# A routed feed-forward kernel: weight casts put ahead of the last shared gates, x copied by another engine, and the last two batches combined half on VectorE and half on TensorE

**Profiler page.** How to read it: one execution, slowest core, us unless ns; L and a number is a source line. 1 busy time by engine, 2 the same in 40 slices (tenths; PEclk the granted TensorE clock), 3 DMA queues, 4 the chain that set the end, 5 groups by cost and what they waited for, 6 DMA issues and landing times.

```text
span 113.2 us, 2194 instructions
## 1 busy us (share of the span) xinstructions
PE 104.1 (92%) x608; PEld 88.2 (78%) x608; DVE 68.0 (60%) x220; ACT 52.2 (46%) x131; POOL 47.7 (42%) x63
## 2 busy tenths in 40 slices
PE   6997998499999978999999999999999999999870
PEld 4776887466688856677889998999999997888650
DVE  1034864546999079878877775684754533123991
ACT  4044673762660295366655753456556545102200
POOL 5280078872777200005653345335535536703610
PEclk9999999959999999999999999999999999999999
DMA  2897999996988446431232424231021120029935
GB/s 36 247 309 240 349 362 360 372 393 174 228 254 274 185 142 188 125 110 60 93 133 73 143 84 136 88 128 54 5 93 40 52 92 0 0 23 381 376 122 210
DMA packets 16736, 19.07 MB, mean 168 GB/s; under 512 B 2338, under 2 KB 13718, under 8 KB 16726
## 3 DMA queue, kind: packets, MB, share of 16 engines
q1 hardware_dynamic: 13302, 12.62, 36.3%
q0 software_dynamic: 1984, 4.46, 11.2%
q10 hardware_dynamic: 1440, 1.86, 4.9%
HBM read 12.64 MB, written 7.21 MB: 175 GB/s over the span
## 4 chain that ended last, share of the span: by engine, by line
PE 60%; ACT 8%; DVE 7%; another core or an unknown queue 7%; issue 6%; DMA 5%; POOL 3%; POOLq 1%; DVEq 0%; ACTq 0%
PE bank L858 42%; PE bank L870 6%; DVE x_area L815 5%; PE bank L1027 4%; PE bank L992 4%; ACT w_all L494 4%; DMA y_area<-_out_by_choice_and_token 3%; ACT cond_area L462 2%; DMA _out_by_choice_and_token<-y_area,dest 2%; ACT hT_area L443 1%; PE bank L885 1%; PE bank L888 1%; POOL _out_by_choice_and_token L412 1%; POOLq L289 1%
## 5 line engine op out<-in xcount | busy, mean ns | idle before, releaser
L412 POOL DMA_INDIRECT _out_by_choice_and_token<-y_area,dest x23 | 23.6, 1025 | 38.0 <-DVE y_area L771 26.3
L858 PE MATMUL bank<-w_all,hsT_hi 128*128 x72 | 21.6, 342 | 0.0
L396 POOL DMA_INDIRECT rows_by_expert<-h_area,slot x16 | 15.7, 978 | 12.8 <-DVE slot L634 8.7
L858 PE MATMUL bank<-hT_area,sh_area 128*128 128x512 f32 (+1 forms) x72 | 18.6, 418 | 0.0
L858 PEld LDWEIGHTS bank<-hT_area,sh_area 128*128 128x128 f32 (+1 forms) x72 | 13.4, 190 | 4.1 <-DVE sh_area L552 0.3
L858 PEld LDWEIGHTS bank<-w_all,hsT_hi 128*128 128x128 f32 x72 | 13.0, 188 | 0.0
L765 DVE TENSOR_TENSOR y_area<-y_area,bank 128x176 f32<-128x176 f32 x23 | 7.7, 336 | 7.3 <-issue 4.2
L509 ACT ACTIVATE y_area<-bank 128x176 f32<-128x176 f32 x23 | 7.3, 317 | 10.2 <-PE bank L858 8.3
L552 DVE TENSOR_TENSOR hsT_lo<-bank,hsT_hi 128x256 fp32r<-128x256 f32 x18 | 7.6, 423 | 6.7 <-ACT hsT_hi L505 5.5
L858 PE MATMUL bank<-w_all,hsT_lo 128*128 x36 | 11.5, 320 | 0.0
L858 PE MATMUL bank<-sh_raw,gated 128*128 128x256 f32 (+1 forms) x48 | 10.8, 380 | 0.6 <-DVE gated L567 0.6
(11 more groups left out here) (130 smaller groups left out, 200.3 us busy)
## 6 DMA issues: line engine op xcount, KB each, us to landing
h_area<-rows_by_expert SPq DMA_DIRECT2D x23, 128.0 KB, 2.0
raw<-in_L_ffn_rw_dram SPq DMA_DIRECT2D x16, 176.0 KB
raw<-in_L_ffn_rw_dram SPq DMA_DIRECT2D x2, 704.0 KB
rows_by_expert<-x_area SPq DMA_DIRECT2D x8, 128.0 KB
y_area<-_out_by_choice_and_token SPq DMA_DIRECT2D x4, 256.0 KB, 4.6
y_area<-_out_by_choice_and_token ACTq DMA_DIRECT2D x4, 256.0 KB, 5.0
out_dram<-x_area SPq DMA_DIRECT2D x3, 256.0 KB, 2.0
sh_raw<-in_L_ffn_sw_dram SPq DMA_DIRECT2D x2, 352.0 KB, 4.2
```

The lines of the kernel that those rows point to most:

```text
L396: nc.gpsimd.indirect_dma_start(out=rows_dram, out_offset=bass.IndirectOffsetOnAxis(ap=slot[:, i, t:t + 1], axis=0), in_=h_sb[:, t, :], in_ ...
L412: nc.gpsimd.indirect_dma_start(out=y_dram, out_offset=bass.IndirectOffsetOnAxis(ap=dest[:, j:j + 1], axis=0), in_=y_sb[j % NBY], in_offset ...
L858: last = nc.tensor.matmul(dst, w, v, start=start and n == 0, stop=stop and n == len(operands) - 1)
```

**Starting point.**

| | us |
|---|---|
| three runs | 114.95, 115.42, 117.10; median 115.42 |
| the profiled execution | 114.82, of which the span of its instructions 113.2 |
| busy in it | PE 104.1 (92%), DVE 68.0 (60%), ACT 52.2 (46%), POOL 47.7 (42%) |
| granted clock of TensorE, mean | 0.985 of full speed |

**Computes.**

```python
h = einsum('bsi,bio->bso', x, W[id]) + b[id][:, None, :]      # one of 16 matrices for each batch
xf = h.reshape(1024, 256)
y = (silu(xf @ sw1) * (xf @ sw3)) @ sw2                       # shared expert, 352 wide
weights, indices = top_k(softmax(xf @ gate_w), 2)             # 8 experts, two chosen for each token
for e in range(8):
    y = y + cw[:, e:e+1] * ((silu(xf @ rw1[e]) * (xf @ rw3[e])) @ rw2[e])   # 176 wide; cw: the weights
return x + y.reshape(x.shape)
```

**Change tried.**

1. POOL makes `expert_no` before the identity's AFFINE_SELECT and before it starts batch 2's matrix load.
2. DVE copies x of batch 0, ACT that of batch 1; before, it was the other way round. DVE's copy stands ahead of `biasT`, which stood ahead of the copy.
3. ACT rounds experts 0 and 1 after the Silu of group 0, 2 and 3 after group 1, and 4 to 7 after group 2. The Silus of groups 3, 4 and 5 then follow one another.
4. DVE makes `at_tile` and the low parts of experts 0 and 1 ahead of the gates of groups 3, 4 and 5.
5. PE runs `shared_down(0, 0)` and `turn_rows(0)` ahead of `table()`.
6. Batches 2 and 3: ACT's copies, POOL's adds, their buffers and two of six diagonals are gone. PE writes the shared results of these batches to banks 0 to 3, after the last tile's results have left them. In each of the two batches DVE adds the shared half 0 to x and weighs it with two instructions; in half 1 PE adds the two diagonal products onto the shared half in PSUM, and DVE adds the sum to x.

The core of the diff:

```diff
+            nc.gpsimd.iota(expert_no[:, :], pattern=[[0, 1]], base=0, channel_multiplier=1).then_inc(expert_no_ready, 1)
             pool.wait_ge(ident_ready, 1)
...
             condition_in(pool, nc.gpsimd, 2)
-            nc.gpsimd.iota(expert_no[:, :], pattern=[[0, 1]], base=0, channel_multiplier=1).then_inc(expert_no_ready, 1)
...
-            for b in range(BH, B):
-                pool.wait_ge(acc_sb_ready, b - BH + 1)
-                x_row = x_sb[:, b].rearrange("p j d -> p (j d)")
-                nc.gpsimd.tensor_tensor(x_row, acc_sb[b - BH][:, :], x_row, ALU.add).then_inc(late_base_ready, 1)
...
-            xT_of(0)
+            xT_of(1)
...
                 shared_silu(g)
-                if 1 <= g <= E // 2:
-                    w13_hi_of(2 * g - 2)
-                    w13_hi_of(2 * g - 1)
+                if g < 2:
+                    w13_hi_of(2 * g)
+                    w13_hi_of(2 * g + 1)
+                if g == 2:
+                    for e in range(4, E):
+                        w13_hi_of(e)
...
-            for b in range(BH, B):
-                act.wait_ge(acc_ready, JS * (b + 1))
-                nc.scalar.copy(acc_sb[b - BH][:, :], acc_ps[b]).then_inc(acc_sb_ready, 1)
...
+            dve.wait_ge(xT_ready, 1)
+            nc.vector.tensor_copy(xT_f32[0], xT_ps[0][:, :]).then_inc(xT_f32_ready[0], 1)
             dve.wait_ge(bias_ps_ready, 1)
...
-            shared_gate(3)
             after("tile")
...
-            shared_gate(4)
             w13_lo_of(0)
             w13_lo_of(1)
+            shared_gate(3)
+            shared_gate(4)
             shared_gate(5)
...
                         weigh(b, i, j)
+                base_of(B - 1 - b, 0, 2 * JS + 1 + b)

             for b in range(BH, B):
-                dve.wait_ge(late_base_ready, b - BH + 1)
-                for j in range(JS):
-                    if b == B - 1 and j == 0:
-                        dve.wait_ge(y_in[b], 16 * TOPK)
-                        for i in range(TOPK):
-                            weigh(b, i, j)
-                        continue
-                    dve.wait_ge(weighed_ready, min(JS * (b - BH) + j + 1, JS + 1))
-                    nc.vector.tensor_tensor(x_sb[:, b, j, :], weighed_ps[b - BH][j], x_sb[:, b, j, :], ALU.add) \
-                        .then_inc(out_ready, 1)
+                dve.wait_ge(y_in[b], 16 * TOPK)
+                dve.wait_ge(base_ready, JS + 3)
+                for i in range(TOPK):
+                    weigh(b, i, 0)
+                dve.wait_ge(weighed_ready, b - BH + 1)
+                nc.vector.tensor_tensor(x_sb[:, b, 1, :], y_acc[b][1], x_sb[:, b, 1, :], ALU.add).then_inc(out_ready, 1)
...
-            table()
             shared_down(0, 0)
             turn_rows(0)
+            table()
...
-            for b in range(1, B):
-                for j in range(JS):
+            for j in range(JS):
+                shared_down(1, j)
+            pe.wait_ge(late_y_ready, NTILE - FIRST_DOWN)
+            for j in range(JS):
+                for b in reversed(range(BH, B)):
                     shared_down(b, j)
...
-                for j in range(1 if b == B - 1 else 0, JS):
-                    add_products(weighed_ps[b - BH][j], [(diagonal[b - BH][j][i][:, :], y_tok[:, b, i, j * D:(j + 1) * D])
-                                                         for i in range(TOPK)], True, True).then_inc(weighed_ready, 1)
+                add_products(y_acc[b][1], [(diagonal[b - BH][i][:, :], y_tok[:, b, i, D:2 * D]) for i in range(TOPK)],
+                             False, True).then_inc(weighed_ready, 1)
```

More of the change, by code:

```diff
@@ L89, in adaln_moe_ffn @@
         gated = sb("gated", [P, NSH, TOK])
-        diagonal = [[[sb(f"diagonal{b}{j}{i}", [P, P]) for i in range(TOPK)] for j in range(JS)] for b in range(B - BH)]
-        acc_sb = [sb(f"acc_sb{i}", [P, JS * D]) for i in range(B - BH)]
+        diagonal = [[sb(f"diagonal{b}{i}", [P, P]) for i in range(TOPK)] for b in range(B - BH)]
         hT_area = sb("hT_area", [P, 2 * KD * TOK], F32R)
@@ L198, in adaln_moe_ffn @@
         sh_b = [bank[3], bank[5], bank[7]]
-        y_acc = [[bank[1][:, 0:D], bank[5][:, D:2 * D]]] + [[bank[n][:, 0:D], bank[n][:, D:2 * D]] for n in (4, 7, 6)]
-        acc_ps = [None] + [bank[n][:, :] for n in (4, 7, 6)]
-        weighed_ps = [[bank[0][:, 0:D], bank[2][:, 0:D]], [bank[1][:, 0:D], bank[3][:, 0:D]]]
+        y_acc = [[bank[1][:, 0:D], bank[5][:, D:2 * D]], [bank[4][:, 0:D], bank[4][:, D:2 * D]],
+                 [bank[0][:, 0:D], bank[2][:, 0:D]], [bank[1][:, 0:D], bank[3][:, 0:D]]]
         x_in = [sem(f"x_in{b}") for b in range(B)]
@@ L649, in w13_lo_of, with base_of @@
                 lo_part(w_all[:, e, LO13:ROW], raw13_rows[:, e, :], w_all[:, e, HI13:LO13]).then_inc(w13_lo_ready, 1)
-            def base_of(b, j):
-                dve.wait_ge(acc_ready, JS * b + j + 1)
+            def base_of(b, j, ready):
+                dve.wait_ge(acc_ready, ready)
                 nc.vector.tensor_tensor(x_sb[:, b, j, :], y_acc[b][j], x_sb[:, b, j, :], ALU.add).then_inc(base_ready, 1)
@@ L759, in _ @@
             dve.wait_ge(filled, 16 * E)
-            base_of(0, 0)
+            base_of(0, 0, 1)
             dve.wait_ge(weighing, 3)
@@ L786, in diagonals_of @@
                 for i in range(TOPK):
-                    nc.vector.tensor_scalar(diagonal[t // JS - BH][t % JS][i][:, :], ident[:, :], weight[:, t, i:i + 1],
+                    nc.vector.tensor_scalar(diagonal[t // JS - BH][i][:, :], ident[:, :], weight[:, t, i:i + 1],
                                             None, ALU.mult).then_inc(diagonal_ready, 1)
@@ L802, in _ @@
                     w2_lo_of(s - 2)
-                if E + 4 <= s < E + 4 + NT // 2 and s - E - 4 + NT // 2 != JS * (B - 1):
+                if E + 4 <= s < E + 4 + NT // 2 and (s - E - 4) % JS == 1:
                     diagonals_of(s - E - 4 + NT // 2)
-            base_of(0, 1)
-            dve.wait_ge(acc_ready, JS * BH)
+            base_of(0, 1, 2)
+            dve.wait_ge(acc_ready, 2 * JS)
             x_row = x_sb[:, 1].rearrange("p j d -> p (j d)")
-            nc.vector.tensor_tensor(x_row, acc_ps[1], x_row, ALU.add).then_inc(base_ready, 1)
+            nc.vector.tensor_tensor(x_row, bank[4][:, :], x_row, ALU.add).then_inc(base_ready, 1)
             def weigh(b, i, j):
@@ L813, in weigh @@
                 if i == 1:
-                    dve.wait_ge(combining, min(t, JS * BH) + 1)
+                    dve.wait_ge(combining, min(t, JS * BH) + b // (B - 1) + 1)
                 nc.vector.scalar_tensor_tensor(
@@ L826, in _, with keep_warm @@
                         weigh(b, i, j)
+                base_of(B - 1 - b, 0, 2 * JS + 1 + b)
             for b in range(BH, B):
[L829 to L838 removed]
+                dve.wait_ge(y_in[b], 16 * TOPK)
[4 more added lines that the diff above has]
+                nc.vector.tensor_tensor(x_sb[:, b, 1, :], y_acc[b][1], x_sb[:, b, 1, :], ALU.add).then_inc(out_ready, 1)
         @block.tensor
         def _(pe):
[L843 removed]
+            def keep_warm(times, unused=2):
                 for _ in range(times):
[L845 removed]
+                    nc.tensor.matmul(bank[unused][:, 0:2 * P], nc.const_aps.tensor(1.0, [P, P], BF16),
                                      nc.const_aps.tensor(1.0, [P, 2 * P], BF16), start=True, stop=True)
@@ L915, in shared_down @@
                 toks = slice(b * S + j * P, b * S + (j + 1) * P)
-                last = add_products(y_acc[b][j],
-                                    [(gated[0:shared_rows(c), c, toks], sh2_raw[0:shared_rows(c), c, :])
-                                     for c in range(NSH)], True, True)
-                last.then_inc(acc_ready, 1)
+                add_products(y_acc[b][j], [(gated[0:shared_rows(c), c, toks], sh2_raw[0:shared_rows(c), c, :])
+                                           for c in range(NSH)], True, b < BH or j == 0).then_inc(acc_ready, 1)
             def ranks(part):
```

11 lines of the change are left out of this document (2 added, 9 removed).

**Outcome.** New time over old: 0.9899, so faster.

The changed kernel takes 113.72 us (median of 18 runs, 113.24 to 115.72); the kernel before, beside it on the same chip, 114.96 (18 runs, 114.11 to 117.10). The ratio is 0.9899, 95% interval 0.9876 to 0.9922: faster by about 1.2 us, within the 2% that the chances called no change. The profiled execution takes 113.78, its span 112.2; before, 114.82.

What follows compares the result with a forecast made beforehand. PE was taken to bound the kernel, with 60% of the chain. Terms 1.2 + 0.7 + 0 = 1.9 us made 114.82 into 112.9 (113.5 from the median); forecast 113.2, range 111.8 to 114.8, likeliest case 112.3 to 114.1.

Steps and rivals of the forecast that it cites:

- the middle: Between the shared expert and tile 0: reordered ACT, DVE and PE work brings the first tile's product forward, 1.2 us won.
- the start: PE's bias product no longer waits for `one_hot`: up to 0.28 us, taken as 0, with 0.3 kept for the range.
- What DVE now does before fits in front: Before group 3's gate: table of tiles and low parts, 2.23 us, fit into DVE's 2.83 us of idle time.
- What is late next is PE itself: Before tile 0: PE cannot start before its own first products end at 41.01, capping the gain at 1.2 us.
- The lower bound of 0.6: Low end of the gain before tile 0: PE's idle time alone, if ACT's copy does not cover the table.
- The wait it was to remove: PE's 0.61 us idle before the shared second product, waiting for DVE's gate of group 4, late because of ACT.
- The end: From first weighing to the end of DVE's last add: 7.21 us becomes 6.53, 0.7 us less.
- It then runs into the wait that ends at 20.09: Early in the kernel: the bias product's gain of up to 0.28 us meets a late release, so 0 was taken.
- Rival (a): ACT at 33.41 stands still at a program place; casts then delay group 4's gate, giving 115.5 us; chance 0.10.
- (b): Last stretch: reads and stores stretch the long weighings; two of 1.49 us stay, time 114.9 us; chance 0.08.
- (c): Last stretch: rows of batches 2 and 3 come late, PE and DVE wait; 113.3 to 113.8 us; chance 0.12.
- (d): PE's 2 us stretch at half clock goes as its earlier idle time shrinks; 111.9 us; chance 0.08.

Runs made afterwards that it cites:

- the start alone: The kernel before with only expert_no made early and x of batch 0 copied by DVE, of batch 1 by ACT; median 115.23 us, ratio 0.9939.

**Why the prediction was right in its time and wrong in its largest term.**

- **The whole.** 113.72 against 113.2 forecast, inside the likeliest case's own 112.3 to 114.1; within 2%, as the larger chance had it. As a gain it is 1.2 of the 1.9 forecast, and that it came so near is in part luck: two errors ran against each other, the middle 1.1 us too high and the start 0.5 too low.
- **The middle, 1.2 forecast, 0.1 measured.** The failed step is "What DVE now does before fits in front": it took DVE's 2.83 us of idleness as free, and asked only who waits for DVE, not who works beside it. POOL's last row scatter was running then. The second step to fall is "What is late next is PE itself": late next was the transfer of tile 0's rows, for which the scatter, SP's load and 1.04 us of PE's time stood in line. The lower bound of 0.6 didn't hold either, since no bound asked what the work moved forward would collide with. Without edit 4 the same working comes out, in executions whose release came early: PE starts at once, and the first tile's product is 1.3 us nearer than in the earlier trace rows.
- **The wait it was to remove.** The 0.61 us of the earlier trace rows belong to executions in which the release of group 3's Silu comes late: two of five profiles with that order have it. One profile was taken for all; the forecast's own remark that these releases come late and at times of their own should have lowered the term. Why this Silu starts 2.3 to 4.9 us after the product that it waits for has ended (34.22 and 38.97 before, 33.75 and 37.08 after), no run shows.
- **The end, 0.7 forecast, 0.60 measured.** Right, by its own steps; the 0.08 missing lies where the first late weighing waits for the add ahead of it, 0.52 from 106.77 to 107.29 instead of 0.33 + 0.08. The cause of the long weighings was POOL's additions, as the experiment that puts them back shows: 1489 ns with them, 485 at most without. With the rule cited in the forecast from the Trainium skill, "SBUF — State Buffer", section "SBUF: two separate sides", this agrees.
- **The start, 0 forecast, 0.47 in the profile, 0.5 by edit 1 alone.** The step "It then runs into the wait that ends at 20.09" failed: ACT's activation behind that wait (20.12 before) starts at 18.94 after the change, and the first product of group 2 keeps its 22.85 to 23.11 us from the first condition product in every profile, so the gain isn't swallowed there.
- **Rival (a), ACT standing still:** fell. The Silu of group 3 starts at 37.08, with no cast behind 38.9. **(b), long weighings from something else:** fell with the additions' experiment. **(c), rows of batches 2 and 3 later than DVE needs them:** fell; PE waits 0.75 us for those of batch 2 and 0.15 for those of batch 3, and DVE loses nothing by it. It shows a little in the two fastest kernels: the end takes 6.90 us with edit 4 undone altogether, where PE waits 1.19 us for batch 2's rows and DVE 0.16 for PE, and 6.83 with the low parts behind the gates. **(d), the half-clock stretch:** its sign came, the granted clock of the profile rose from 0.985 to 0.995, and it bought nothing, because PE waits for DVE at 29.29 anyway. Where the stretch falls behind that wait, as in the profile of the start alone, it costs 1.55 us. PE's idle time ahead of it, 1.92 us, was 1.93 after the change, where the clock stayed full, so the runs don't show what brings it on. Of the 18 runs, the three fastest (113.24 to 113.33) have a mean clock of 0.980 or 0.981, and those at 1.000 lie between 113.51 and 114.13.

**What to carry to other kernels.**

Idle time of an engine is free only if nothing that runs beside it is slowed: before moving work into a gap, list what the other engines do in that gap, POOL's indirect transfers above all, and follow each of them to who waits for its data. Here low parts that no tile before the sixth reads, and a table, were put beside the one scatter that the first tile waited for. And a wait seen in one profile is worth its size only if a second profile of the same order shows it too.

**What the runs showed of the hardware.**

In these traces an indirect transfer on POOL was held by some of DVE's TENSOR_TENSORs on two SBUF operands, and then took a further 0.83 to 0.88 us from the end of the last of them. The trace of the kernel before had the sign, in a place where nobody waits (POOL, then DVE):

```profile
51.35 1.42 POOL L412 DMA_INDIRECT _out_by_choice_and_token<-y_area,dest  x1 [13.90 <-DVE y_area L771]
53.77 1.48 POOL L412 DMA_INDIRECT _out_by_choice_and_token<-y_area,dest  x1 [1.00 <-DVE y_area L771]
56.25 0.98 POOL L412 DMA_INDIRECT _out_by_choice_and_token<-y_area,dest  x1 [1.00 <-DVE y_area L771]
...
51.21 0.68 DVE L552 TENSOR_TENSOR sh_area<-raw,hT_area 88x512 fp32r<-88x512 f32 x1
...
53.70 0.68 DVE L552 TENSOR_TENSOR sh_area<-raw,hT_area 88x512 fp32r<-88x512 f32 x1
```

51.21 + 0.68 + 0.88 is 52.77, where the first scatter ends; the second works out the same, and the third, beside instructions that read PSUM, takes its 0.98. The Trainium skill, "SBUF — State Buffer", section "Who interferes with whom", says that a probe saw no stall of such transfers by `tensor_tensor`, and infers that it leaves the writing of their descriptors alone; here the transfers were held, and the runs decide. Whether it is that writing or the reading of the row numbers (`slot`, `dest`) that was held, no run separates. Not each overlap holds the scatter, though. In the changed kernel a low part of the shared weights begins 0.26 us into a scatter, and that takes its usual 0.96:

```profile
28.31 0.96 POOL L392 DMA_INDIRECT rows_by_expert<-h_area,slot  x1 [0.30 <-issue]
...
28.57 0.67 DVE L543 TENSOR_TENSOR sh_area<-sh_raw,sh_area 128x512 fp32r<-128x512 f32 x1
```

That is so in all 14 profiles (begun 0.25 to 0.26 us into the scatter), and so it is for a low part that begins 0.69 to 0.71 us into a scatter and one that ends 0.10 to 0.13 us into the next. The instructions that did hold one began 0.21 to 0.24 us into it, or 0.07 to 0.14 us ahead of it. That looks as if being under way some 0.25 us into the scatter decided, but this can't be all: a TENSOR_TENSOR of 128x128 on two SBUF operands (`picked_area<-chosen,shift`) is under way from 0.18 to 0.47 us into a scatter in all 14, and that takes 0.96 too. No run varied the moment or the kind of operand alone.
